# Moving the statistics of batches 1 to 3, the gates and the bias products out of setup and into the first slots of attention 0

**Profile.** The page is one execution under the profiler, slowest core; times in us unless marked ns, Lnnn a source line. Parts: engine busy times, 40 slices in busy tenths (PEclk is TensorE's granted clock), DMA queues, the critical chain, the costliest instruction groups (busy, mean ns, idle before and its releaser), DMA issues. The chain is left out here.

```text
span 1284.8 us, 25194 instructions; the slowest of 8 cores (1267.1 to 1284.8 us)
## 1 busy us (share of the span) xinstructions
PE 1205.9 (94%) x9681; PEld 525.9 (41%) x9681; DVE 904.5 (70%) x2161; ACT 725.3 (56%) x963; POOL 854.6 (67%) x597
## 2 busy tenths in 40 slices
PE   3599999999999999999999999999999999888887
PEld 3244444444444444444444444444453434111243
DVE  6767776777767777777767768776647786879245
ACT  3265555655566555555545555655476653267686
POOL 2367888788787788766777776777256652994066
PEclk9899999999999999999999999999987888589999
DMA  8000000000000000000000000000000003120000
GB/s 242 26 10 10 9 10 18 9 10 10 9 18 10 9 1 2 1 2 1 2 2 1 2 1 2 2 1 2 1 1 1 1 1 99 53 62 9 1 1 9
DMA packets 11371, 21.22 MB, mean 17 GB/s; under 512 B 1116, under 2 KB 5468, under 8 KB 10996
## 3 DMA queue, kind: packets, MB, share of 16 engines
q1 hardware_dynamic: 10212, 19.08, 5.0%
q10 hardware_dynamic: 1040, 0.52, 0.2%
HBM read 19.34 MB, written 0.26 MB: 15 GB/s over the span
## 5 line engine op out<-in xcount | busy, mean ns | idle before, releaser
L1151 POOL TENSOR_TENSOR total<-total,probs 128x1024 f32<-128x1024 f32 (+3 forms) x279 | 457.1, 1639 | 21.0
L1010 ACT ACTIVATE probs<-pair_banks 128x1024 f32<-128x1024 f32 (+3 forms) x352 | 268.3, 794 | 193.2 <-PE pair_banks L876 131.5
L1253 DVE CUSTOM_DVE_ANT_0 masked<-pair_banks,consts_sb 128x256 bf16<-128x256 f32 (+3 forms) x512 | 220.3, 487 | 73.6 <-PE pair_banks L916 73.6
L887 PE MATMUL o<-probs,values 128*64 128x512 f32 (+3 forms) x1408 | 255.5, 488 | 0.0
L1151 POOL TENSOR_TENSOR total<-probs 128x1024 f32<-128x1024 f32 x31 | 73.2, 2360 | 200.2 <-ACT probs L1010 200.2
L1256 DVE TENSOR_REDUCE maxima<-pair_banks 128x2 f32<-128x1024 f32 x128 | 152.7, 1215 | 36.9 <-PE pair_banks L916 36.8
L1687 POOL TENSOR_TENSOR hidden_low<-active,hidden_high 128x512 f16<-128x512 f32 x100 | 116.8, 1175 | 85.5 <-ACT hidden_high L1654 82.7
L887 PEld LDWEIGHTS o<-probs,values 128*64 128x64 f32 x1408 | 82.4, 136 | 112.5 <-issue 111.9
L859 PE MATMUL pair_banks<-q_high,k_high 64*128 64x512 f16 (+3 forms) x768 | 126.9, 327 | 1.0 <-DVEq L1244 1.0
L863 PE MATMUL pair_banks<-q_low,k_high 64*128 64x512 f16 (+3 forms) x768 | 125.2, 323 | 0.0
L861 PE MATMUL pair_banks<-q_high,k_low 64*128 64x512 f16 (+3 forms) x768 | 125.1, 323 | 0.0
(11 more groups left out here) (340 smaller groups left out, 2360.9 us busy)
## 6 DMA issues: line engine op xcount, KB each, us to landing
w_raw<-in_w SPq DMA_DIRECT2D x16, 256.0 KB, 2.6
mlp_raw<-in_up SPq DMA_DIRECT2D x9, 256.0 KB, 2.7
mlp_raw<-in_down SPq DMA_DIRECT2D x9, 256.0 KB, 2.7
xT<-in_xT SPq DMA_DIRECT2D x1, 2048.0 KB, 11.7
w_qkv_raw<-in_w_qkv SPq DMA_DIRECT2D x3, 512.0 KB, 11.9
tokens<-in_L_attn_x SPq DMA_DIRECT2D x3, 512.0 KB, 13.5
rope_sb<-in_rope SPq DMA_DIRECT2D x1, 1536.0 KB, 8.9
wmod<-in_wmod SPq DMA_DIRECT2D x1, 768.0 KB, 8.8
```

The source lines that it names most:

```text
L887: pe.matmul(o_psum[DH0 * s:DH0 * (s + 1), c, q0 - c * CHUNK:q0 - c * CHUNK + n], v[i % 2][:, j, s, :], probs_of(i, u)[:, s, :], start=(j = ...
L1010: nc.scalar.activation(probs_of(i, u), src[:, :, 0:unit(u)[3]], ACT.Exp, scale=SCALE).then_inc(probs_ready, 1)
L1151: nc.gpsimd.tensor_tensor(acc, so_far, probs_of(i, u), ALU.add).then_inc(added, 1)
L1253: nc.vector.tensor_tensor_reduce(masked[turn.bank][:, s, here], src[:, s, here], const(chip, "mask_strip")[:, CHUNK - n:], 1.0, LOWEST, AL ...
```

**Old kernel.**

| | us |
|---|---|
| two timed runs of the kernel before | 1287.08 and 1446.01, median 1366.54 |
| profiled execution, its own time | 1286.6 |
| its span on the slowest core (core 1) | 1284.8 |
| spans of the other cores | 1267.1 to 1284.2 |
| PE busy | 1205.9 (94%) |
| DVE busy | 904.5 (70%) |
| POOL busy | 854.6 (67%) |
| ACT busy | 725.3 (56%) |

**Reference program.**

```python
mod = (_silu(L0_c) @ L0_wmod).reshape(L0_c.shape[0], 6, 1, -1)     # x: (4, 1024, 128)
sa, ca, ga, sb, cb, gb = (mod[:, k] for k in range(6))
ga = (2 * (ga >= 0) - 1) * jnp.maximum(jnp.abs(ga), 0.25)          # gb the same
h = _layernorm(x, axis=-1) * (1 + ca) + sa
x = x + ga * _L0_attn_ref(h, w_qkv, b_qkv, w_out, b_out)           # 16 heads of 64, causal
...                                                                # experts of layer 0, then layer 1
```

**Modification.** In `setup`, everything that serves batches 1 to 3, the magnitudes of the gates and the bias products go; `bias_total` and the copies of the modulation stay. The loads of batches 1 to 3 are issued behind those of `w_out`, `trial_bits` and `w_router1`. In `attention0`, slot -1: VectorE sums the tokens first, ScalarE forms the means ahead of its first job and squares and deviations ahead of the copy of v, GpSimd centres, and VectorE forms gates, bias products and inverses last. GpSimd's other jobs move from slot -1 to slots 0 (`add_bias`), 1 (`norm`) and 3 (`later_weights`).

```diff
 # setup
@@ sync
-            for b in range(1, BATCH):
-                sp.dma_start(tokens_of(b), x_view[:, b * BT:(b + 1) * BT, :]).then_inc(loaded_x[b], 16)
             sp.dma_start(chip.w_out[:].rearrange("p a c -> p (a c)"), dram["w_out"]).then_inc(loaded_w_out, 16)
             sp.dma_start(chip.trial_bits[:].rearrange("p r j -> p (r j)"), dram["trial_bits"]).then_inc(loaded_rest, 16)
             sp.dma_start(chip.w_router1[:], dram["L1_ffn_Wr"]).then_inc(loaded_rest, 16)
+            for b in range(1, BATCH):
+                sp.dma_start(tokens_of(b), x_view[:, b * BT:(b + 1) * BT, :]).then_inc(chip.loaded_x[b], 16)
@@ scalar
-            for b in range(1, BATCH):
-                square(b)
-            for b in range(1, BATCH):
-                deviate(b)
@@ gpsimd
-            for b in POOL_BATCHES:
-
-                pool.wait_ge(mean_ready, b + 1)
-                nc.gpsimd.tensor_tensor(tokens_of(b), tokens_of(b), per_channel(mean, b), ALU.subtract).then_inc(centred_by_pool, 1)
@@ vector
             for t in (1, 2):
                 low_weights(t)
-            for b in range(1, BATCH):
-                means(b)
             modulation(1)
-            for n, k in enumerate((GA, GB)):
...
-            variances(1)
-            variances(2)
 
             dve.wait_ge(wb_done, 1)
-            link(nc.vector.tensor_tensor(bias_total[:], wb_psum[:, 0:1], col(chip, "b_out"), ALU.add))
-            link(nc.vector.tensor_scalar(chip.g_bias[:, 0, :], mod[:, 0, GA, :], bias_total[:, 0:1], None, ALU.mult))
-            link(nc.vector.tensor_scalar(chip.g_bias[:, 1, :], mod[:, 1, GA, :], col(chip, "bv"), None, ALU.mult))
...
-            variances(3)
-            for b in range(1, BATCH):
-                inverses(b)
+            link(nc.vector.tensor_tensor(chip.bias_total[:], wb_psum[:, 0:1], col(chip, "b_out"), ALU.add))
 # attention0
@@ scalar
+            def means():
+                for b in range(1, BATCH):
+
+                    act.wait_ge(summed, b)
+                    nc.scalar.mul(token_mean[:, tiles_of(b)], token_sum[:, tiles_of(b)], 1.0 / CH).then_inc(mean_ready, 1)
+
+            def squares(b):
+
+                act.wait_ge(centred, b)
+                spare = probs[PROBS_RING - b][:].rearrange("p c (t n) -> p (c t) n", n=CH)
+                for k in range((b - 1) * OWN_TILES, b * OWN_TILES):
+                    ins = nc.scalar.activation(spare[:, k % OWN_TILES, :], chip.tokens[:, k, :], ACT.Square, accum_out=token_square[:, k:k + 1])
+                ins.then_inc(squared, 1)
+
+            def deviations():
+
+                act.wait_ge(squared, BATCH - 1)
+                nc.scalar.activation(token_deviation[:], token_square[:], ACT.Sqrt, bias=chip.eps[:, 0:1], scale=1.0 / CH).then_inc(deviation_ready, 1)
+
             def slot(i, order, turn):
                 nxt, n_par = i + 1, (i + 1) % 2
+                if i == -1:
+                    means()
                 for x in order:
+                    if i == -1 and x == ("v",):
+                        for b in range(1, BATCH):
+                            squares(b)
+                        deviations()
@@ gpsimd
+            def centre(b):
+                here = chip.tokens[:, tiles_of(b), :]
+
+                pool.wait_ge(mean_ready, b)
+                nc.gpsimd.tensor_tensor(here, here, token_mean[:, tiles_of(b)].unsqueeze(2).broadcast_to([P, OWN_TILES, CH]), ALU.subtract)\
+                    .then_inc(centred, 1)
...
                 if i == -1:
-                    for k in range(4):
-                        norm(1, k)
-
-                    pool.wait_ge(chip.xT_loaded, 16)
-                    for k in range(4):
-                        add_bias(0, k)
-                    later_weights()
+                    for b in range(1, BATCH):
+                        centre(b)
+                    gate_weights()
...
                     if u % 2 and u < 10:
 
                         batch = i // PAIRS + 1
-                        if i % PAIRS == PAIRS - 2 and batch < BATCH:
+                        if i == 0:
+                            add_bias(0, u // 2 - 1)
+                        elif i == 1:
+                            norm(1, u // 2 - 1)
+                        elif i == 3:
+                            later_weights(u // 2 - 1)
+                        elif i % PAIRS == PAIRS - 2 and batch < BATCH:
                             add_bias(batch, u // 2 - 1)
@@ vector
+            def sums():
+                for b in range(1, BATCH):
+
+                    dve.wait_ge(chip.loaded_x[b], 16)
+                    nc.vector.tensor_reduce(token_sum[:, tiles_of(b)], chip.tokens[:, tiles_of(b), :], AX_X, ALU.add).then_inc(summed, 1)
+
+            def gates_and_biases():
+                mod = chip.mod
...
+                dve.sem_inc(bias_ready, 1)
+
+                dve.wait_ge(deviation_ready, 1)
+                nc.vector.reciprocal(chip.token_inverse1[:], token_deviation[:]).then_inc(inverses_ready, 1)
...
             def slot(i, order, turn):
+                if i == -1:
+                    sums()
                 for x in order:
...
+                if i == -1:
+                    gates_and_biases()
```

More of the change, by code:

```diff
@@ L198, in setup @@
         wb_psum = ctx.enter_context(nc.psum_tensor("wb_psum", [P, CHUNK], F32))
-        bias_total = sb("bias_total", [P, 1], F32)
         h_psum = [ctx.enter_context(nc.psum_tensor(f"h_psum{c}", [P, CHUNK], F32)) for c in range(OWN_CHUNKS)]
         first_tokens = sb("first_tokens", [P, BT, CH], F32)
-        squares = [sb(f"squares{n}", [P, BT, CH], F32) for n in range(2)]
-        mean, deviation = (sb(what, [P, NTILE], F32) for what in ("token_mean", "token_deviation1"))
-        variance = sb("token_variance", [P, NTILE], F32)
+        squares = sb("squares", [P, BT, CH], F32)
+        mean, variance, deviation, inverse = (sb(what, [P, BT], F32) for what in ("own_mean", "own_variance", "own_deviation1", "own_inverse1"))
         wmod = sb("wmod", [P, 2, 6 * CH], F32)
@@ L207, in setup @@
         silu = sb("silu", [P, 3, 2 * BATCH], F32)
-        mag = sb("mag", [P, 2, 2, 2, BATCH], F32)
         h32 = [sb(f"h32_{c}", [P, CHUNK], F32) for c in range(OWN_CHUNKS)]
         loaded_const, loaded_cols, loaded_wmod = sem("loaded_const"), sem("loaded_cols"), sem("loaded_wmod")
-        loaded_x = [sem(f"loaded_x{b}") for b in range(BATCH)]
         loaded_qkv = [sem(f"loaded_qkv{t}") for t in range(3)]
@@ L215, in setup @@
         eps_ready, silu_exp, silu_ready, mod_done, mod_ready = (sem(w) for w in ("eps_ready", "silu_exp", "silu_ready", "mod_done", "mod_ready"))
-        mean_ready, centred_ready, square_ready, variance_ready, deviation_ready = (
-            sem(w) for w in ("mean_ready", "centred_ready", "square_ready", "variance_ready", "deviation_ready"))
+        centred_ready, square_ready, variance_ready, deviation_ready = (
+            sem(w) for w in ("centred_ready", "square_ready", "variance_ready", "deviation_ready"))
         normed_ready, h_turned, high_ready, h32_ready = (sem(w) for w in ("normed_ready", "h_turned", "high_ready", "h32_ready"))
-        centred_by_pool = sem("centred_by_pool")
         w_high_ready, wb_done = sem("w_high_ready"), sem("wb_done")
         dve_chain, pool_chain = sem("setup_dve_chain"), sem("setup_pool_chain")
-        POOL_BATCHES = (2, 3)
         x_view = dram["L0_attn_x"].rearrange("b (t p) c -> p (b t) c", p=P)
@@ L228, in tokens_of, with per_channel @@
             return first_tokens[:] if b == 0 else chip.tokens[:, (b - 1) * BT:b * BT, :]
[L230 to L234, removed]
+        def per_channel(a):
+            return a[:].unsqueeze(2).broadcast_to([P, BT, CH])
         def h_half(a, c):
@@ L258, in _ @@
         def _(act):
-            act.dma_start(tokens_of(0), x_view[:, 0:BT, :]).then_inc(loaded_x[0], 16)
+            act.dma_start(tokens_of(0), x_view[:, 0:BT, :]).then_inc(chip.loaded_x[0], 16)
             act.wait_ge(loaded_cols, 16)
@@ L265, in _ @@
             act.wait_ge(eps_ready, 1)
[L267 to L287, removed]
+            act.wait_ge(centred_ready, 1)
+            nc.scalar.square(squares[:], first_tokens[:]).then_inc(square_ready, 1)
+            act.wait_ge(variance_ready, 1)
+            nc.scalar.activation(deviation[:], variance[:], ACT.Sqrt, bias=chip.eps[:, 0:1], scale=1.0 / CH).then_inc(deviation_ready, 1)
             for t in range(3):
@@ L370, in _ @@
             nc.vector.tensor_tensor(silu[:, 2, :], silu[:, 0, :], c_cols, ALU.mult).then_inc(silu_ready, 1)
[L372 to L389, removed]
             def modulation(layer):
@@ L394, in modulation @@
                 link(nc.vector.tensor_copy(mod[:, layer, :, :].rearrange("p k b -> p (k b)"), mod_psum[layer][:, 0:6 * BATCH]))
-                for k in (CA, CB):
+                for k in (CA, CB) if layer == 0 else ():
                     link(nc.vector.tensor_scalar(mod[:, layer, k, :], mod[:, layer, k, :], 1.0, None, ALU.add))
@@ L406, in _ @@
```

(82 more changed lines are left out.)

**Outcome.** The edit saved 1.0% of the run time.

| | us |
|---|---|
| changed kernel, median of 11 timed runs | 1274.75 |
| kernel before, median of 10 timed runs | 1287.89 |
| ratio, changed to before | 0.9895, 95% interval 0.9856 to 0.9935 |
| profiled execution of the changed kernel, its own time | 1274.38 |
| its spans | 1258.6 to 1272.6 (slowest: core 3) |

The kernel became about 13 us faster, 1.05%. The page of the profile after, on its slowest core: busy times, and the tenths that answer to those shown of before.

The account below looks back on a forecast made before the run. The prediction took the end of setup as the bound where the change acts, then TensorE's own work. Terms -16.5 + 1.3 + 0.7 + 0.5 = -14 us gave 1273 us against 1287.1, range 1263 to 1282.

Parts of the forecast that it names:

- the main mechanism: End of setup: TensorE idles 13.01 us until VectorE's last reciprocals; an earlier start should end the kernel earlier by nearly as much.
- GpSimd's moved jobs: Attention 0, slots 0, 1 and 3: GpSimd gets some 2 us more in each; 0.5 us allowed.
- Start of attention 0: End of setup: the first matmul of attention comes at about 23.3 us instead of 39.9, so -16.5 us.
- The step that missed: Setup: VectorE's own-batch chain ends with the low weights at 22.39 us, as in the kernel before.
- w_out no longer behind the tokens: End of setup: w_out's product no longer waits for token loads; second modulation's copy and bias_total remain, put at 0.4 us.
- The head of slot -1: Slot -1's start: VectorE's three sums, 3.6 us, delay ScalarE's means and k_high; maxima move 1 to 1.5 us, summed as +1.3.
- ScalarE's squares: Slot -1: 24 squares, 9.6 us, just fit a 12.73 us gap; may push v and shift 0 to 2 us, summed as +0.7.
- The strongest rival of the forecast: Several slots: late GpSimd additions fill the exponentials' ring, TensorE stalls at lower clock; costs 20 us, ends at 1293; no separate chance.

**Why the prediction was right, and which of its terms were not.**

**The main cause.** The kernel before spent the end of setup in one chain on VectorE, the statistics of batches that attention 0 does not need for its first slots, while TensorE stood idle for 13.01 us (on core 1). With that chain moved behind the start, attention 0 begins at a mean of 25.0 us instead of 40.4: 15.3 us before rounding. No run put that chain back by itself; the cause is read from the traces, in which the first matmul starts 0.54 us (before) and 0.53 us (after) behind VectorE's last instruction of setup. TensorE sets the pace from there on, so that most of it reaches the end: 1274.75 us against 1287.89, ratio 0.9895 (0.9856 to 0.9935). The forecast was 1273, in 1263 to 1282: the time and the main mechanism were right, and of its terms the one of GpSimd's moved jobs failed.

**Start of attention 0: -16.5 forecast, -15.3 measured.** The step that missed was that VectorE's low weights would end when they did before; they ended at a mean of 24.2 us instead of 22.9. Two of them took 3.77 us in place of 2.35, since GpSimd's `h_low`, which used to come after their end, behind the centring of the tokens, now runs beside them and is itself slowed from 2.26 to 3.25. With `h_low` held back they took 2.35 and 2.27 us again. The Trainium skill, SBUF — State Buffer, section "Who interferes with whom", says that a VectorE instruction with two SBUF inputs contends with a GpSimd instruction that reads SBUF, and the section "Summary: rules for kernel authors" that the second of the two to issue waits until the first has finished. By that rule the trace agrees: of the four instructions the first kept its 1.15 us, and the three that started while the other engine was busy took 1.68, 2.13 and 2.17 instead of 1.22, 1.15 and 1.22.

**w_out no longer behind the tokens: right.** With the loads in the old order the changed kernel started attention 0 at 28.8 us instead of 25.0, VectorE waiting 3.42 us for the products of `w_out`. The new order alone, in the kernel before, changed nothing (40.6 against 40.4).

**The head of slot -1: +1.3 forecast, at most +0.6 measured.** VectorE now sums three batches first and ScalarE's means wait for the sums. ScalarE's first job, k_high, started 3.8 us into the block instead of 2.75, where 4.2 was forecast. From the first matmul to the first copy of v it took a mean of 19.06 us instead of 18.48. In the kernel before with only the loads reordered it took 18.91, so part of the 0.6 is not the change's.

**ScalarE's squares: +0.7 forecast, nothing measured.** The 24 squares of the tokens of batches 1 to 3, which ScalarE now forms ahead of the copy of v, were put at 9.6 us. They are 24 pairs of a 0.30 us square and a 0.19 us read of the accumulator, which overlap: one starts every 0.29 us, 7.1 us in all. They ended at 36.8 to 39.4 us, over 5 us ahead of that copy.

**GpSimd's jobs in slots 0, 1 and 3: +0.5 forecast, about +4.4 measured.** This is the step that failed. It took the three jobs as one kind, some 2 us each. The bias (1.9 us) and the normalisation (2.4 us) cost next to nothing: with all three jobs put back into slot -1 attention 0, up to its last copy of v, took 864.3 us, as with `later_weights` alone put back. On core 1 the normalisation put the last addition of slot 1 off by 1.9 us, and the row sums behind it had 1.9 us of slack (read with all three jobs put back). But `later_weights` is 4.8 us, and slot 3 is a slot where GpSimd also forms a part of the expert weights. The last addition of the slot came 4.6 us later against the copy of v than before (9.83 us behind it instead of 5.24); the row sums had 2.4 us of slack (the additions ended at 168.66 and the sums started at 171.06). So they started 2.3 us later against the copy (9.97 us behind it instead of 7.64), and TensorE, which came to them a little sooner, waited 2.61 us. On five of eight cores the granted clock fell to 1.2 GHz for 3.4 us behind that wait, a mean of 0.72 over the next 6 us, where it stayed 1.00 on the others: the slot grew from 27.8 to 31.8 us with the fall, to 30.1 without, and the one ahead of it from 27.4 to 28.1. With `later_weights` back in slot -1 both were 27.4 us on all cores, attention 0 took 864.3 us in place of 868.6 (864.0 before), and the times were 1262.0 and 1263.6 us against 1276.5 to 1281.1 for the kernel before on the same chip.

**The sum.** Start -15.3, attention 0 +4.7, the rest -1.1 by the means: -11.7 in mean span (1275.6 to 1263.9). The gain at the start was overrated by 1.2 us and the cost of `later_weights` underrated by 3.9; the cost of slot -1, head and squares together, was overrated by 1.4, and 0.3 us came back in other slots. That leaves -10.7 at the last copy of v where -14 was forecast. The measured medians are 13.1 apart, nearer to the forecast than the mechanism was, and that nearness is luck: the interval (1.44% to 0.65% of 1287.89, so 18.5 to 8.4 us) holds both. The -1.1 behind attention 0 isn't put down to the change: the slowest core of both profiles had a granted clock of about 0.8 over some 120 us there, as had one other core in each, against 0.96 on a core without it, and these cores took some 5 to 13 us longer from the last copy of v to the end than the mean of the rest. What picks these cores is not settled here.

The strongest rival of the forecast, additions that come late and a TensorE that stalls at a lower clock in several slots for 20 us, was real, but in one slot: about 4 us.

**What to carry to other kernels.**

A block's end is paid by every engine: ask of each operation ahead of it who reads it first, and let what is read later run behind it. When work is moved onto an engine with idle time, compare all that it adds ahead of the one result that the bounding engine waits for in that slot with the slack of that result, here 4.8 us against 2.4, and do not go by the engine's idle share. Work that is freed from an engine's queue lets the next job of that queue start earlier, and that job may then run against another engine's: look at what will overlap, also where nothing was edited.

**What the runs showed of the hardware.**

- VectorE's scalar_tensor_tensor and GpSimd's tensor_tensor, all operands in SBUF, do not run side by side: overlapped, two and two took 3.77 and 3.24 us, one pair behind the other 2.35 and 2.27.
- A wait of 2.61 to 2.66 us on TensorE had two outcomes in one launch: on five cores the granted clock fell to the 1.2 GHz level behind it for 3.4 us (mean 0.72 over 6 us), on three it stayed at 2.4 GHz. The fall cost 1.7 us, the wait 2.3. Early in attention 0 all cores have a longer stretch at 1.2 GHz: it had lasted 13.7 us on the three cores that later kept the clock and 10.2 us on the five others. The same split holds in the profiles with the old order of the loads and with `h_low` held back, 24 cores in all; why the two go together is not shown.
- A ScalarE activation of 128x128 with an accumulator output is two instructions of 0.30 and 0.19 us that overlap, one pair every 0.29 us.
- Two cores of eight had a granted clock of 0.81 over 120 us near the end, and they were the slowest of the launch. The stretch, columns as above: core 3 of the changed kernel with it, then core 4 without.

```profile
958.00:1078.00 120.00, 115.93 (x452) 48.06 (x450) 92.83 (x237) 65.92 (x110) 59.62 (x53) 0.81 0.08 27
```

```profile
958.00:1078.00 120.00, 108.34 (x472) 45.36 (x470) 99.21 (x253) 65.94 (x110) 67.33 (x66) 0.96 0.09 29
```
